# Four graph layers as a software pipeline on one core: another order of turns

**Trace summary.** The page is one execution under the profiler, slowest core; times in us unless marked ns, Lnnn a source line. Parts: engine busy times, 40 slices in busy tenths (PEclk is TensorE's granted clock), DMA queues, the critical chain, the costliest instruction groups (busy, mean ns, idle before and its releaser), DMA issues. The chain is left out here.

```text
span 4480.4 us, 105828 instructions
## 1 busy us (share of the span) xinstructions
PE 4331.6 (97%) x29064; PEld 3406.0 (76%) x29064; DVE 3218.0 (72%) x12997; ACT 2850.3 (64%) x8453; POOL 1009.2 (23%) x974
## 2 busy tenths in 40 slices
PE   6899999999999999999999999999999999999996
PEld 4677777777777777777777777777777777777764
DVE  2677777777777777777777777777777777777763
ACT  2466666666666666666666666666666666666653
POOL 1222222222222222222222222222222222222210
PEclk7899999999999999999999999999999999999997
DMA  2010110110110110110110110110110110110000
GB/s 79 27 32 20 34 32 21 34 33 21 34 33 20 33 35 21 33 35 21 32 35 21 32 35 20 33 35 20 33 35 21 32 34 21 32 35 21 28 20 10
DMA packets 126370, 132.49 MB, mean 30 GB/s; under 512 B 7744, under 2 KB 124480, under 8 KB 125504
## 3 DMA queue, kind: packets, MB, share of 16 engines
q1 hardware_dynamic: 125632, 124.20, 8.6%
HBM read 107.40 MB, written 16.78 MB: 28 GB/s over the span
## 5 line engine op out<-in xcount | busy, mean ns | idle before, releaser
L432 ACT ACTIVATE pr_A<-pr_A,nmax_A 128x256 f32<-128x256 f32 x1024 | 509.8, 505 | 113.2 <-DVE nmax_A L779 113.2
L432 ACT ACTIVATE pr_D<-pr_D,nmax_D 128x256 f32<-128x256 f32 x1024 | 507.6, 505 | 2.3 <-DVE nmax_D L779 2.3
L477 PE MATMUL bank_B<-hT_B,w_s 128*128 128x256 f32 x2048 | 488.8, 382 | 2.5 <-ACT hT_B L408 2.5
L437 ACT ACTIVATE pT_D<-bank_D 128x512 f32<-128x512 f32 x512 | 302.8, 591 | 287.0 <-PE bank_D L583 286.9
L779 DVE CUSTOM_DVE_ANT_0 pr_A<-bank_A,mask_A 128x256 f32<-128x256 f32 x1024 | 385.4, 418 | 134.4 <-PE bank_A L477 87.3
L477 PE MATMUL bank_B<-w_s,ffT 128*128 128x256 f32 x2048 | 473.5, 379 | 0.0
L477 PEld LDWEIGHTS bank_B<-w_s,ffT 128*128 128x128 f32 x2048 | 384.1, 190 | 49.5
L779 DVE CUSTOM_DVE_ANT_0 pr_D<-bank_D,mask_D 128x256 f32<-128x256 f32 x1024 | 381.5, 420 | 40.1 <-PE bank_D L477 37.5
L477 PEld LDWEIGHTS bank_B<-hT_B,w_s 128*128 128x128 f32 x2048 | 371.6, 192 | 44.9 <-ACT hT_B L408 3.5
L317 POOL TENSOR_TENSOR rstd_B<-var_B,power 128x2 f32<-128x2 f32 x192 | 144.7, 754 | 1028.9 <-DVE var_B L729 1028.9
L437 ACT ACTIVATE pT_A<-bank_A 128x512 f32<-128x512 f32 x512 | 303.3, 592 | 79.4 <-PE bank_A L583 78.7
(11 more groups left out here) (166 smaller groups left out, 9698.4 us busy)
## 6 DMA issues: line engine op xcount, KB each, us to landing
adji_A<-adj SPq DMA_DIRECT2D x64, 256.0 KB, 2.6
xin_A<-x SPq DMA_DIRECT2D x64, 256.0 KB, 2.8
adji_B<-adj SPq DMA_DIRECT2D x64, 256.0 KB, 3.6
xin_B<-x SPq DMA_DIRECT2D x64, 256.0 KB, 3.8
adji_C<-adj SPq DMA_DIRECT2D x64, 256.0 KB, 3.8
adji_D<-adj SPq DMA_DIRECT2D x64, 256.0 KB, 3.8
out<-xo SPq DMA_DIRECT2D x64, 256.0 KB, 2.2
w_s<-w SPq DMA_DIRECT2D x2, 1024.0 KB, 8.0
```

What stands on the lines that cost most here:

```text
L432: nc.scalar.activation(pr[s][:, h % GROUP, t, :], pr[s][:, h % GROUP, t, :], ACT.Exp, scale=-1.0, bias=nmax[s][:, h, t:t + 1], accum_out=r ...
L437: nc.scalar.activation(pT[s][:, h % GROUP], b[h % 2][:], ACT.Copy).then_inc(sem(s, "pT_ready"), 1)
L477: return nc.tensor.matmul(o, lhsT, rhs, start=start, stop=stop, **k)
```

**Timings so far.**

| | before |
|---|---|
| time, median of 3 | 4494.58 us (4489.34 to 4496.58) |
| the profiled execution | 4482.13 us, span 4480.4 us |
| TensorE matmul (PE) busy | 4331.6 us, 97% of the span |
| VectorE (DVE) busy | 3218.0 us, 72% |
| ScalarE (ACT) busy | 2850.3 us, 64% |
| GpSimd (POOL) busy | 1009.2 us, 23% |
| DMA | 132.49 MB, mean 30 GB/s |
| granted TensorE clock | 0.983 of full speed |

**Task.**

```python
h = relu(layernorm(x)); x = x + L0(h, adj)  # 8-head masked attention, layernorm, ff 256->1024->256, layernorm
h = relu(layernorm(x)); x = x + L1(h, adj)  # relu(x @ W_upd + mean of the neighbours' x @ W_msg + bias)
h = relu(layernorm(x)); x = x + L2(h, adj)  # 4 heads, additive scores by edge type, leaky relu, softmax
h = relu(layernorm(x)); x = x + L3(h, adj)  # 8-head masked attention, output projection
```

**Patch.** The string of turns and the steps with which B, C and D begin a round are other ones. The step lists, the lags and all instructions stay.

```diff
 LAG = {"A": 0, "B": 2, "C": 3, "D": 4}
-FIRST_STEP = {"A": 0, "B": 23, "C": 28, "D": 16}
+FIRST_STEP = {"A": 0, "B": 21, "C": 30, "D": 2}
 UNROLLED = 4
-TURNS = ("ADDABDAADDDACBCDACBCDDABADDBDDDBDACDBACDDAADBACCACDACADDBDCAACBDDCDDBDDADCBADCAADDAABACCCDDCADBBACAC"
-         "ADADADCBADBABCDAACCDAABBCABCADCCCADBAACCDAAAADCABCBCBDACABACCCDBACDAADDCDBCCCDAADA")
+TURNS = ("CCBCCDACCABBCAACABDBBACCDABBDBADBAACCDBBAADADBDACDACBDADBAACADACDABADBCCDDACDDDBCADADBDACBDDDDCDCABA"
+         "CDABCADBACDABAADCCADADCCDADCDADAADDADDCDACACAABADBDADADAACCBDCCAADACCCCCBDDADCDDAA")
```

**Outcome.** Run time went up by 3.1%.

The kernel after takes 4634.82 us, median of 4 (4627.57 to 4637.14), beside 4494.47 us of the kernel before: a ratio of 1.0309, interval 1.0296 to 1.0322. It is 3.1% slower. The profiled execution has a span of 4635.4 us, 155.0 more than before; the medians are 140.3 us apart, mostly because the execution of before that was profiled took 4482.1 us, 12 us less than its median.

The account below looks back on a forecast made before the run. TensorE was taken to bound the kernel, busy 989.59 of 1000 us in the middle. Waits of 124 us (2.0 us a graph, 62 rounds) and about 10 us at the end gave 4494.6 + 134, near 4630 us, range 4520 to 4730.

Parts of the forecast that it names:

- The waits: Waits on TensorE, the main term: new waits less about 0.5 us of old idle time, net 2.0 us a graph, 124 us.
- 1.1 us ahead of D's turn: D's turn 4 directly behind D's scores 3 waits for their row maximum; 1.12 us where nothing stood between them before.
- 0.7 ahead of A's: Only one turn stands between A's scores 3 and A's turn 4, so TensorE waits about 0.7 us.
- 0.7 for ScalarE: 18 us of ScalarE's exps and moves beside roughly 20 of TensorE: the last turns and weighs wait some 0.7 us.
- the credit of 0.5 us for old idle time: About 0.5 us a graph of the old idle time of TensorE was to fall away against the new waits.
- One reading behind the forecast: Between D's scores and D's turn in the kernel before, one transposition was read as giving a wait of 0.15 us.
- The scores: Two score pairs per round run joined before and two after (A with D, twice); the term is near zero.
- D with A: One of the two score pairs per round counted as joined in the kernel before; joined eight and eight took 1.45 us.
- The ends: Layer 3 of the last two graphs runs more alone, as D starts a round at step 2, not 16: about 10 us.
- The way to the other side: VectorE runs ahead, hiding the waits, and first-half ff steps remove old waits (0.7 us a graph): about 4460 us; faster 0.12.
- The sum: Waits and end together add 134 us to 4494.6 us, near 4630 us.

Follow-up runs that it names:

- half moves: The kernel after, with stages A and D copying one of two halves of the transposed probabilities, which the weigh step reads twice: 4670.75 us (1.0389).

**Why the prediction was right.**

Forecast were 4630 us, slower; measured 4634.8 us. The direction, the places of the main waits and their size were right. Other steps were not, and that the total came within 5 us is in part luck: their errors largely cancel.

**The main cause** is idle time of TensorE in the middle rounds: 200.3 us after, 62.4 us before, so 137.9 of the 155.0 us by which the profiled span grew. In the new order the last feed-forward product of stage B comes at letter 99 of 182. In the letters behind it the second halves of both attentions and stage C's run together, and the turns of A and D (the transpositions of the probabilities) stand directly behind their score steps or nearly so. TensorE then waits for row maxima and exps: 1.02, 0.43, 0.87 and 0.26 us in a round. ScalarE is busy 9.6 of 10.3 us in that stretch, TensorE 8.0. In the kernel before, a stretch of the same length keeps ScalarE as busy, 10.0 us, but three products of stage B stand among the turns, and TensorE is busy 10.15 us.

**What shows it.** In the kernel before, one projection step of 1.7 us was moved from ahead of a turn to behind it: 4651 us, for 4489 us, with a wait of 1.9 us at that turn. So the order alone costs this much. In the kernel after, C's scores 1 were put ahead of D's turn: the wait of 1.02 us there went to zero, but those for A's exps grew from 0.87 to 2.1 us, and the time was 4652 us, no less than the 4635 us without the move. So it is not one missing step in one place. When in addition ScalarE copied only half of what it moves, TensorE waited 18.6 us less for exps in 28 rounds and 15.6 us more for VectorE, and the time was 4636 us. That the stretch as a whole has too little work of TensorE beside the two attentions fits all this, but is argued and not shown: the run that moved B's last product into the stretch moved the steps that follow it as well, 3.3 us of VectorE's work, and took 4891 us.

**The waits (forecast: net 2.0 us a round, 124 us).** The new waits were forecast as 1.1 us ahead of D's turn, 0.7 ahead of A's and 0.7 for ScalarE, 2.5 us; measured were 1.02, 0.43 and 0.87, and 0.26 ahead of C's, which was not forecast, 2.58 us. The step that failed is the credit of 0.5 us for old idle time. The 0.7 us of idle time that a round has on average before are mostly those of every fourth round, in which the loop jumps (2.2 us), and these stay. In the other rounds only 0.25 us could go, and idle time rose to 2.70 us. What took the place of the credit is that TensorE's work in such a round takes 0.6 us less, 65.9 for 66.5, and so the round grew by 1.8 us, from 66.78 to 68.59. One reading behind the forecast was also short: where D's turn had waited only 0.15 us, A's scores stood ahead of it beside the one transposition that was named.

**The scores (forecast: near zero).** Wrong, and hidden by other terms. I had read "D with A" of the kernel before as joined. It was not: steps of VectorE and ScalarE stand between the two, and the program joins only neighbours. The two score steps merely came one behind the other on TensorE and overlapped of themselves, in 1.45 us. After, two pairs of A and D are truly joined, each in 1.07 us for 16 matmul instructions, as long as 8 take alone, and a third pair comes one behind the other in 1.38 us. From start to next start all scores of two rounds take 15.7 us for 17.4, a gain of 0.85 us a round. Most of it was given back by the turns of A and D: behind a wait or beside scores the four transpositions take 0.5 to 0.66 us to the next start, between other work 0.44, and by the same count they cost 0.7 us a round more. The remaining 0.5 us by which TensorE's work became shorter is spread over many steps. None of this was foreseen. On the overlap, the Trainium skill, "TensorE: Matmul & The Clock Gate", section "The mechanism" of Part 3, describes tiles on different row groups of the array as overlapping; the trace agrees, with 1.07 us for sixteen.

**The clock (not in the forecast).** It fell in six of 56 middle rounds, and in none before, each 1.0 to 3.5 us longer for it, 15 us in all. Falls in the first and last rounds are inside the other terms.

**The ends (forecast: 10 us more).** Right in direction, too small: what follows the last of the 63 rounds is 26.5 us longer and what comes ahead of the first 7.2 us shorter, 19.3 us in all. D begins a round at its step 2, so the last two graphs' layer 3 run nearly alone, at a mean clock of 0.64 of full speed for 0.72 before.

**The way to the other side** (VectorE ahead, the waits hidden, 4460 us) did not come: each of the waits came in nearly every round.

**The sum.** The forecast adds 134 us, the two profiled spans lie 155.0 us apart, and the medians 140.3, mostly because the profiled execution of before was 12 us faster than its median. Part of the closeness of 4630 to 4634.8 is this.

**What to carry to other kernels.**

Where one in-order engine is the bottleneck and the others are busy two thirds of the time on average, look at the average by stretch of the round: steps without a dependency on the busy helpers are a stock to be spread over it. The slower order here differs from the faster in a stretch where ScalarE is nearly full in both (9.6 and 10.0 of 10.3 us) and only one has the products of another stage between the turns. Whether it would do as well to shift the two attentions against each other, no run here tried. Ahead of each step that waits for another engine, count the bottleneck engine's work between it and what it waits for; this count forecast each of the waits here to within 0.3 us, and missed one of 0.26 us. See also whether the step waits for data or for a buffer to come free: the turns that waited for a row maximum waited for a PSUM bank, with their data ready. And take the idle time of the kernel before apart by kind of round before some of it is credited. Before a filler is moved, see which steps follow from it on the other engines, for they move too.

**What the runs showed of the hardware.**

- Orders with regular waits of about 1 us lost clock in the middle rounds, and the one without did not: none of 56 rounds in the kernel before, 6 in the kernel after, 12 with C's scores ahead of D's turn, 16 with one step of the kernel before moved behind a turn (1.9 us of wait), and all 56 with 2.9 us of wait ahead of C's turn. But neither the longest gap nor the sum of the waits foretells the number. The kernel before has a gap of 2.7 us at a jump and no fall. With half moves, TensorE had the same instructions and 55 us less idle time between the marks than the kernel after, but the clock fell in 33 of 56 rounds and the kernel was 36 us slower. Why 33 and not 6 with so alike a round stays open.
- Two groups of eight score matmuls on different rows, issued one group behind the other, take 1.38 to 1.45 us together; interleaved by the program, 1.07 us, as long as one group alone.
- Every fourth round, at the jump of the loop unrolled four times, is about 2.2 us longer, in both kernels alike (before 68.98 for 66.78 us, after 70.78 for 68.59, rounds with a fall of the clock left out): some 33 us in which neither order has a part.
